# A decoder layer with windowed attention: score blocks per window of 16 tokens, value products over 64-row halves

**Profiler page.** How to read it: one execution, slowest core, us unless ns; L and a number is a source line. 1 busy time by engine, 2 the same in 40 slices (tenths; PEclk the granted TensorE clock), 3 DMA queues, 4 the chain that set the end, 5 groups by cost and what they waited for, 6 DMA issues and landing times.

```text
span 1775.9 us, 36923 instructions
## 1 busy us (share of the span) xinstructions
PE 1635.2 (92%) x12279; PEld 1314.4 (74%) x12310; DVE 1140.6 (64%) x2091; ACT 1027.2 (58%) x1716; POOL 1174.5 (66%) x892
## 2 busy tenths in 40 slices
PE   5369999999999999999999999999999999999997
PEld 4257778777777877777777777877777787777775
DVE  5247585766758666675766758576675856667643
ACT  2235656565566555656555565656556656565654
POOL 4556676666667667676766667676666766666665
PEclk9579999999999999999999999999999999999999
DMA  2310010100001000000100001010000100000000
GB/s 74 103 30 7 2 27 2 20 7 12 14 0 26 0 19 8 9 17 0 23 3 16 11 8 19 0 20 7 13 14 0 26 0 19 7 1 17 0 6 7
DMA packets 105557, 26.27 MB, mean 15 GB/s; under 512 B 81906, under 2 KB 103348, under 8 KB 105524
## 3 DMA queue, kind: packets, MB, share of 16 engines
q1 hardware_dynamic: 104288, 25.41, 6.4%
q10 hardware_dynamic: 1236, 0.44, 0.1%
HBM read 13.22 MB, written 4.19 MB: 10 GB/s over the span
## 4 chain that ended last, share of the span: by engine, by line
PE 61%; issue 16%; POOL 12%; ACT 5%; DVE 3%; SPq 2%; ACTq 1%; DMA 0%; POOLq 0%; DVEq 0%
PE pair L395 9%; PE ring L548 9%; POOL hL L1072 9%; PE ring L550 8%; PE ring L549 8%; PE y_ps L548 5%; PE y_ps L549 4%; PE y_ps L550 4%; PE pair L476 2%; PE ring L543 2%; PE pair L393 1%; DVE late L887 1%; ACT hH L723 1%; ACT L675 1%; SPq L345 1%
## 5 line engine op out<-in xcount | busy, mean ns | idle before, releaser
L1072 POOL TENSOR_TENSOR hL<-sh,hH 128x512 fp32r<-128x512 f32 x512 | 660.3, 1291 | 443.0 <-ACT hH L723 443.0
L758 ACT ACTIVATE sh<-ring 128x512 f32<-128x512 f32 x512 | 306.6, 599 | 450.3 <-PE ring L550 441.0
L983 DVE TENSOR_TENSOR sh<-sh,ring 128x512 f32<-128x512 f32 x512 | 347.0, 680 | 251.6 <-PE ring L550 242.3
L723 ACT CAST hH<-sh 128x512 fp32r<-128x512 f32 x512 | 313.6, 612 | 56.4 <-DVE sh L983 51.7
L548 PE MATMUL ring<-x2H,wH 128*128 128x512 f32 x512 | 219.1, 428 | 26.2 <-ACT sh L758 15.4
L548 PE MATMUL y_ps<-hH,wH 128*128 128x512 f32 x512 | 225.4, 440 | 17.9 <-POOL hL L1072 17.9
L548 PE MATMUL ring<-xsH,wH 128*128 128x512 f32 x512 | 219.4, 428 | 0.0
L395 PE MATMUL pair<-late,qo 128*128 128x128 f32 x1152 | 191.3, 312 | 17.8 <-ACT vS L669 14.8
L550 PE MATMUL y_ps<-hH,wL 128*128 128x512 f32 x512 | 201.9, 394 | 0.0
L549 PE MATMUL y_ps<-hL,wH 128*128 128x512 f32 x512 | 201.8, 394 | 0.0
L550 PE MATMUL ring<-xsH,wL 128*128 128x512 f32 x512 | 201.6, 394 | 0.0
(11 more groups left out here) (135 smaller groups left out, 2736.7 us busy)
## 6 DMA issues: line engine op xcount, KB each, us to landing
Vst<-vS SPq DMA_DIRECT2D x448, 16.0 KB, 1.8
x_in<-in_x SPq DMA_DIRECT2D x16, 256.0 KB, 3.0
out<-yo SPq DMA_DIRECT2D x16, 256.0 KB, 2.3
sh<-in_w_gate SPq DMA_DIRECT2D x8, 256.0 KB, 3.5
Vst<-vS SPq DMA_DIRECT2D x128, 5.5 KB
sh<-in_w_up SPq DMA_DIRECT2D x8, 256.0 KB, 2.9
sh<-in_w_down SPq DMA_DIRECT2D x8, 256.0 KB, 2.9
ctx_in<-in_ctx SPq DMA_DIRECT2D x16, 115.5 KB
```

The lines of the kernel that those rows point to most:

```text
L723: sc.copy(hH[:, n % 2, :], sh[:, n % 4, :]).then_inc(hH_ready, 1)
L758: sc.activation(sh[:, n % 4, :], ring[GATE_BANK[n % FC]][:, :], ACT.Silu).then_inc(silu_ready, 1)
L983: ve.tensor_tensor(sh[:, n % 4, :], sh[:, n % 4, :], ring[UP_BANK[n % FC]][:, :], ALU.mult)\
L1072: po.tensor_tensor(hL[:, n % 4, :], sh[:, n % 4, :], hH[:, n % 2, :].bitcast(F32), ALU.subtract)\
```

**Old kernel.**

| | before |
|---|---|
| time, median of 3 runs | 1777.07 us (1776.94 to 1777.91) |
| the profiled execution | 1777.75 us, span 1775.9 us |
| PE busy | 1635.2 us (92%), 12279 instructions |
| DVE, ACT, POOL busy | 1140.6, 1027.2, 1174.5 us |
| POOL L1043, scaling of the probabilities | 64 x 2134 ns |
| PE idle in L476 until DVE L887 (transposes) | 22.6 us, 19 times |
| PE idle in L476 until the DMA of Vst | 10.4 us, once |
| PE idle in L548 until POOL hL / ACT sh | 17.9 / 15.4 us |
| PEclk, granted TensorE clock | 1.00 from 120 us on, 0.82 and 0.58 in the first two 60 us |

**Reference program.**

```python
def _chunk_attention(x, Wq, bq, Wk, bk, Wv, bv, chunk):      # chunk = 16
    xr = x.reshape(B * nC, chunk, D)                         # after padding
    q, k, v = (heads(_linear(xr, W, b)) for ...)             # (B*nC, 16 heads, 16, 8)
    attn = softmax(einsum('bhqd,bhkd->bhqk', q, k) * SCALE, axis=-1)
    return einsum('bhqk,bhkd->bhqd', attn, v) ...
...
x = layernorm(x + (local_out + atrous_out) @ Wo.T + bo)
x = layernorm(x + cross_attention(x, ctx_768))
x = layernorm(x + expert_ffn(x))                             # 8 experts, dense, F = 512
```

**Change tried.** Scores: each block's two windows become two products of 64 query columns by 64 key columns, written to the lower and upper 64 partitions of PSUM; no pair of different windows is formed, and the mask with its matmul is gone. All that follows handles half the elements, two sequences at a time. Values: the value product runs over 64 rows (one window) at a time, alternating between two PSUM banks, one for local and one for dilated blocks, in four phases a group; ScalarE and VectorE add the banks (`oc`, `ot`). `Pt` holds all four sequences. `Vst` is laid out by way of DRAM (`v_loc`, `v_atr`), 7 + 24 DMA issues a group in place of 40. `hH` has four buffers in place of two. The table `AT` is new, and SyncE now follows one too.

```diff
-        Pt = late[:, :].rearrange("p (s g j k) -> p s g j k", s=2, g=NQ, j=NBLK)
+        Pt = late[:, :].rearrange("p (b j v w k) -> p b j v w k", b=T, j=NBLK, v=2, w=2)
...
-        hH = sb("hH", [P, 2, 512], F32R)
+        hH = sb("hH", [P, 4, 512], F32R)
...
-        def tokens(view, j):
+        def keys(view, j, s):
             if j < NLOC:
-                return view[..., BLK * j:BLK * (j + 1)]
...
+                return view[..., BLK * j + CHUNK * s:BLK * j + CHUNK * (s + 1)]
+            at = j - NLOC + DIL * CHUNK * s if j < NLOC + DIL else j - NLOC - DIL + DIL * BLK + s
+            return view[..., at:at + DIL * (CHUNK - 1) + 1:DIL]
...
+                    elif name == "vs":
+                        sp.wait_ge(vS_ready, g + 1)
+                        for j in range(NLOC):
+                            sp.dma_start(v_loc[j].rearrange("b k c -> k b c"), vS[BLK * j:BLK * (j + 1)])\
+                                .then_inc(rows_out, 16)
...
+                                if which == "L":
+                                    sp.dma_start(Vst[own, 0:NLOC, :, y, :].rearrange("p j b c -> p (j b) c"),
+                                                 v_loc[:, :, CHUNK * s:CHUNK * (s + 1), cut]
+                                                 .rearrange("j b k c -> k (j b) c")).then_inc(vloc_in, 16)
...
-                def scores(bank, operands):
-                    nc_pe.matmul(bank, mrow[:, :], mcol[:, :], start=True, stop=False)
-                    for n, (q, k) in enumerate(operands):
-                        ins = nc_pe.matmul(bank[:, n * P:(n + 1) * P], q, k, start=False, stop=(n == len(operands) - 1))
+                def scores(bank, b, j, q):
+                    for s in range(WIN):
+                        ins = nc_pe.matmul(bank[BLK * 2 * s:BLK * 2 * (s + 1)], q[s], keys(Kq[:, :, b, :], j, s),
+                                           start=True, stop=True)
                     return ins
...
-                        for j, p, dst in blocks:
-                            for q in range(NQ):
-                                ins = nc_pe.matmul(dst[BLK * q:BLK * (q + 1)], Vcol[:, b, j, q, :], p[:, q],
-                                                   start=(b == 0 and j == 0), stop=(b == T - 1 and j == NBLK - 1))
...
+                        for b in range(2 * p, 2 * p + 2):
+                            local = [(phase, j, BLK * j + CHUNK * phase, 1, CHUNK) for j in range(NLOC)]
+                            s = 1 - phase
+                            far = [(s, NLOC + r, r + DIL * CHUNK * s, DIL, CHUNK) for r in range(DIL)]
+                            for j, r, half in ((NLOC + DIL, 0, 0), (NLOC + DIL, 1, 1), (NBLK - 1, 2, 1)):
+                                if half == s:
+                                    far.append((s, j, DIL * BLK + r, DIL, len(atrous_half(r))))
+                            for n in range(max(len(local), len(far))):
+                                for x in range(QUAD):
+                                    for bank, blocks in ((0, local), (1, far)):
+                                        if n < len(blocks):
+                                            s, j, at, step_, k = blocks[n]
+                                            rows = slice(CHUNK * QUAD * s, CHUNK * QUAD * (s + 1))
+                                            at += b * P
+                                            ins = nc_pe.matmul(
+                                                t[BLK * x:BLK * (x + 1), bank, at:at + step_ * (k - 1) + 1:step_],
+                                                Vcol[rows, b, j, x], Pt[rows, b, j, x // 2, x % 2, 0:k],
+                                                start=True, stop=True)
...
-                if n or not first:
-                    act.wait_ge(down_done, NCH * f + n - 1)
-                sc.copy(hH[:, n % 2, :], sh[:, n % 4, :]).then_inc(hH_ready, 1)
+                if n >= 4 or not first:
+                    act.wait_ge(down_done, NCH * f + n - 3)
+                sc.copy(hH[:, n % 4, :], sh[:, n % 4, :]).then_inc(hH_ready, 1)
...
+                    elif name == "ot":
+                        dve.wait_ge(oL_ready, g + 1)
+                        ve.tensor_tensor(oT, pair[PAIR["av"]][:, 1, :].rearrange("p (b t) -> p b t", b=T), oT, ALU.add)\
+                            .then_inc(oT_ready, 1)
```

More of the change, by code:

```diff
@@ L45 @@
 EPS = 1e-5
-MASKED = -1e30
 BANK = 512
 SBLK = 8
+WIN = 2
 C_ID = 0
 C_HEADV = C_ID + P
-C_HEADQ = C_HEADV + HEADS
+C_HEADQ = C_HEADV + NQ
 C_KEEP = C_HEADQ + QUAD
-C_MROW = C_KEEP
-C_MCOL = C_MROW + P
-C_ALL = C_MCOL + BANK
+C_ALL = C_KEEP
 def block_tokens(j):
@@ L73, in constants @@
     c[:, C_ID:C_ID + P] = np.eye(P)
[L74 to L80, removed]
-    return c
-JOBS = ["xt", "qk", "vn", "sc_last"] + [f"sc{b}" for b in range(T)]
-JOBS += ["av", "kv", "wo", "x1t", "qx", "sx", "pt", "ax", "x2t", "rt"]
+    head = p[:, None] // HD
+    c[:, C_HEADV:C_HEADV + NQ] = np.arange(NQ)[None] == head // 8 * 2 + head % 2
+    c[:, C_HEADQ:C_HEADQ + QUAD] = np.arange(QUAD)[None] == head // 2 % 2 * 2 + head // 4 % 2
+    return c
+JOBS = ["xt", "qk", "vn", "sc_last", "sc0", "sc1", "av", "kv", "wo", "x1t", "qx", "sx", "pt", "ax", "x2t", "rt"]
 assert len(JOBS) % 2 == 0
@@ L90 @@
 DONE_PER = len(JOBS) // 2
-LOC_DMAS = NLOC * QUAD
-ATR_DMAS = (DIL + 3) * QUAD
+LOC_DMAS = WIN * QUAD
+ATR_DMAS = 2 * WIN * QUAD
+ROW_DMAS = NLOC + DIL
 def atrous_half(r):
@@ L139 @@
 GATE_BANK, UP_BANK, XS_BANK = (0, 2, 2, 1), (1, 0, 0, 2), 1
-DVE_ATT_LINKS = 26
+DVE_ATT_LINKS = 22
 DVE_FFN_LINKS = 3
@@ L239, in build_decoder @@
-        x2T = views[7]
-        Vx = views[8][0:LC, :].rearrange("p (b d) -> p b d", b=T)
+        views = [big[:, TOK * n:TOK * (n + 1)] for n in range(5)]
+        assert T * NBLK * NQ * CHUNK <= 4 * TOK + T * LC
+        x1T, QxT = views[0], views[1].rearrange("p (b t) -> p b t", b=T)
+        PxT = views[0][0:LC, :].rearrange("p (b t) -> p b t", b=T)
+        r1, r2, x1 = (views[n].rearrange("p (b d) -> p b d", b=T) for n in (2, 1, 3))
+        x2T = views[2]
+        Px = big[:, 4 * TOK:4 * TOK + T * LC].rearrange("p (b k) -> p b k", b=T)
@@ L241, in build_decoder @@
+        Vx = big[0:LC, 4 * TOK + T * LC:].rearrange("p (b d) -> p b d", b=T)
         x2 = sb("x2", [P, T, P])
-        cst_in = big[:, 0:C_ALL - C_KEEP]
-        smax = sb("smax", [P, SBLK * NQ])
-        prec = sb("prec", [P, 2, NQ * NBLK])
+        smax = sb("smax", [P, 2 * SBLK * NQ])
+        prec = sb("prec", [P, 2 * NQ * NBLK])
         bst = sb("bst", [P, T, 6])
@@ L300, in walk, with no_ffn @@
                     run_att("piece", (n,))
-        def tokens(view, j):
+        def no_ffn(n, place):
+            pass
+        def keys(view, j, s):
             if j < NLOC:
-                return view[..., BLK * j:BLK * (j + 1)]
[L306 to L311, removed]
+                return view[..., BLK * j + CHUNK * s:BLK * j + CHUNK * (s + 1)]
+            at = j - NLOC + DIL * CHUNK * s if j < NLOC + DIL else j - NLOC - DIL + DIL * BLK + s
+            return view[..., at:at + DIL * (CHUNK - 1) + 1:DIL]
         block = stack.enter_context(nc.Block())
@@ L317, in _ @@
         def _(sp):
-            for dst, src in ((cs[:, :], cst[:, 0:C_KEEP]), (cst_in, cst[:, C_KEEP:C_ALL]),
+            for dst, src in ((cs[:, :], cst[:, 0:C_KEEP]),
                              (cols[:, 0:1], bq), (cols[:, 1:2], bk), (cols[:, 2:3], bv),
@@ L324, in _, with load, load_piece @@
                 sp.dma_start(dst, src).then_inc(params_in, 16)
[L326 to L329, removed]
+            def load(g):
                 sp.dma_start(x_in[:, :, :], x[bass.ds(g * T, T)].rearrange("b t d -> t b d")).then_inc(x_loaded, 16)
                 sp.dma_start(ctx_in[:, :, :], ctx[bass.ds(g * T, T)].rearrange("b t d -> t b d")).then_inc(ctx_loaded, 16)
-            def store(f):
-                sp.wait_ge(out_ready, f + 1)
-                sp.dma_start(out[bass.ds(f * T, T)].rearrange("b t d -> t b d"), yo[:, :, :]).then_inc(out_stored, 16)
[L337 to L360, removed]
+            def load_piece(n):
                 m, e = n // E, n % E
@@ new lines, in run_att, with step @@
+            def run_att(g, first=False, last=False, before=None):
+                def step(name, args):
+                    if name == "xl" and not last:
+                        sp.wait_ge(pair_done[PAIR["xt"]], done_at("xt", g))
+                        sp.wait_ge(xb_ready, 2 * g + 1)
+                        load(g + 1)
+                    elif name == "vs":
[3 more added lines that the diff above has]
+                                .then_inc(rows_out, 16)
+                        for r in range(DIL):
+                            n = len(range(r, P, DIL))
+                            sp.dma_start(v_atr[r, :, 0:n].rearrange("b k c -> k b c"), vS[r:P:DIL]).then_inc(rows_out, 16)
+                    elif name == "vd":
+                        which, = args
+                        if which == "L":
```

(162 more changed lines are left out.)

142 lines of the change are left out of this document (46 added, 96 removed), and 33 rows, old and new, of the table AT.

**Effect.** The kernel now needs 6.4% more time.

The changed kernel takes 1890.86 us (median of 4 runs, 1887.31 to 1893.40) against 1777.37 us before: 1.0637 times as long, 95% interval 1.0619 to 1.0655. The forecast was 1717 us.

What follows compares the result with a forecast made beforehand. TensorE was taken to bound the kernel, busy 277 of 288 us; 33 (mask) + 46 (score overlap) - 40 (value instructions) + 21 (transposes' wait) = 60 us less, 1717 us, range 1660 to 1782 us.

Steps and rivals of the forecast that it cites:

- 256 more value instructions: Value products per group, 288 to 544 instructions: at 14 ns each 122 us in place of 82, 40 us more.
- the sum: Whole kernel: 33 + 46 - 40 + 21 = 60 us less, giving 1717 us.
- the strongest way to the other side: Narrow matmuls cost 17.9 ns regardless of columns, score halves do not overlap: 1797 us; chance of slower 0.16.
- 33 us for the mask: TensorE's mask matmul removed: 0.23 us, nine times a group, 33 us saved over 16 groups.
- 46 us for overlap: Score products on TensorE: narrow ones on different output partitions overlap, 82 us in place of 128, 46 us less.
- The factor 0.64: Ratio 17.9 to 28 ns, taken from narrow value products and applied to the scores: 128 us becomes 82.
- 128 us from one row of eight instructions: Score level before: 1152 instructions at 0.89 us for eight, 128 us when they run in a row.
- The wait for the two-deep transposes: Value product's wait for transposes, 1.39 us in the turn shown, should go: 15 turns, 21 us saved.
- The four buffers of hH change little: More buffers for hH: claimed to change little, with no time of its own in the forecast.
- GpSimd's halved work: Halved work of softmax, scaling and transposes: brings little by itself, as POOL is near 197 of 288 us.

**Why the prediction was wrong.**

**The main cause.** TensorE's loop body grew from 1655 to 2298 instructions and is fetched anew in each turn, ten packets of 16 KB, where the kernel before fetched nothing in its steady turns. TensorE pauses some 3 us at each back edge and 1.9 to 2.7 us behind the value products, and mostly runs at the lower clock for a while after; each of the 23 pauses of the steady turns has a packet of instructions under way, and ends 1.2 to 1.9 us behind it. A kernel with the same stages, in which the dilated value products gave way to fewer, wider matmuls that keep TensorE longer (2.5 us a turn for 1.4), and whose body was placed so that it stays, took 1759.9 us: 131 us less than the changed kernel's 1890.9, more than the whole loss of 113.5 us. That fetching by itself costs time, whatever the products, is shown by position alone. The body of that kernel had been moved by 64 idle instructions ahead of TensorE's work; without them the kernel fetched nine packets a turn and took 1818.3 us, 58 us more. The kernel before, its loop body untouched and moved by 192 instructions, went from 1776.9 to 1862.4 us, of which 18 us are the added instructions' own. The 131 us hold a second part, the pause behind the dense run of small products. It vanished even in a kernel that still fetched everything, with the dilated products of one sequence of four replaced, and that one took 1834.2 us, 57 us less than the changed one.

**The step that failed.** The prediction said that TensorE's instructions and the waits between them are what counts, and priced 256 more value instructions by their duration, 40 us. Their duration was no trouble: a turn spends 6.2 us on them in place of 5.2. What they cost is place in the instruction memory, and that had no term in the sum, nor in the strongest way to the other side (1797 us, by slower products). The row that would have warned was on the page before: 19 packets of instructions in 1776 us, where the 14 turns of a loop fetched anew would need over a hundred (156 in the changed kernel). So the loop lived in the engine's memory, and its length was a budget.

**Scores: right in the difference, low in both levels.** Forecast were 33 us for the mask and 46 us for overlap; a turn's scores and mask went from 11.4 to 6.2 us, 83 us over 16 groups. The factor 0.64 for narrow products that overlap held: with nine mask matmuls at 0.23 us taken off, the scores took 9.3 us a turn before, and 6.2 / 9.3 is 0.66. Their level was too low, 128 us from one row of eight instructions at 0.89 us. Other rows of eight took 1.38 to 1.54 us, and 16 turns come to 149 us before and 99 us after (forecast 82 us).

**Value products: direction right, size too high.** 40 us were forecast at 14 ns an instruction. The turns show 11.4 ns (6.2 us for 544) and 1.0 us more each, 16 us.

**The wait for the two-deep transposes: the number is luck.** The page had it at 22.6 us, it is gone from TensorE's waits, and 21 us were forecast. But the 1.39 us that the forecast took for the wait of one turn is the time of the transposes themselves; TensorE waited 0.37 us there. In the steady turns, from 300 to 1600 us, the wait was 4.5 us in all (12 times, 0.4 us at most). 17.7 of the 22.6 us fell into the first 320 us.

**"The four buffers of hH change little", and GpSimd's halved work taken as bringing little: wrong, a second step that failed.** Nothing in the sum stood for the new order of GpSimd's list. Waits of the down product for hL rose from 17.9 to 92.4 us although GpSimd's busy time fell by 70 us. The order did it: a scaling that waits 3.95 us for VectorE stands ahead of the next hL. With three of GpSimd's steps placed elsewhere and nothing else changed, the changed kernel took 1833.0 us, 58 us less; without the fetching the same move was worth 32 us (1759.9 to 1728.0).

**The sum.** With both costs taken away the kernel took 1728.0 us, 49 us less than before, near the forecast 60. That is near, but not the sum confirmed: the replaced products take 1.1 us a turn more than those left out, and the transposes' wait was mostly not there to be saved. What the sum left out, 131 and 32 us, was worth over twice the forecast gain. That kernel does not compute the dilated value products; the complete change in a body short enough to stay was not tried.

The Trainium skill, Advanced Engine Details and Errata, section ISA Cache, gives 128 KB of instruction memory for TensorE, in lines of 16 KB, 256 instructions each. The packets here agree, all 16 KB in the steady part, and a body of 2298 instructions would by that figure need 144 KB, an estimate. The section adds that there are only two lines. The kernel before goes against that: its body, an estimated 103 KB by the same figure, ran 12 turns without one packet. The Trainium skill, Runtime: NRT & Kernel Launch, section Instruction fetch mechanics, says that a long kernel need not fit and that crossing a block is mostly hidden, and that a taken branch out of the window stalls. The traces agree on the branch, 3 us at each back edge. They agree on most crossings, as of ten packets a turn only two come with a pause; but the crossing among small matmuls cost 1.9 to 2.7 us a turn.

**What to carry to other kernels.**

A steady loop whose page shows nearly no instruction packets has a length budget: count the instructions of the busiest engine's body, fp32 passes and weight loads included, before work is cut into more, smaller matmuls. A body near the limit can be pushed out by code that merely stands ahead of it, so after any edit look at the instruction queue's line first, and try moving the loop before blaming the edit. In a list worked in order, a step that may wait belongs behind the short one that the critical engine needs, however idle its engine is. And a piece of the chain of waits is the time of the work that ended a wait; how long the engine waited stands in its own row.

**What the runs showed of the hardware.**

The position of a loop in the program decided 58 us with 64 instructions: 1759.9 us against 1818.3 for the kernel whose dilated value products gave way to one wider matmul for each sequence and phase. All eleven kernels fit one reading in their later turns; it was not shown by itself: packets in a turn are the 256-instruction blocks that the body touches and one more fetched ahead, and the body stays when these are at most eight. It needs one number that was fitted and not measured: each loop must begin 48 to 53 instructions later than the count of the built program says. By the reading the body of 1655 touches seven or eight blocks depending on its place, 1754 likewise, 2298 nine at best. The body of 1786, with two wide matmuls as replacement, can touch seven only if it begins within six instructions of a block's start. Its nine runs took 1783.5 to 1857.5 us, and in the one that was profiled the packets ended only in the fifth turn; why it settles late is open.

A pause of 1.9 to 3.5 us at a back edge or behind the value products was followed by a low-clock stretch in 22 of 23 cases in the changed kernel. Between 300 and 1600 us there were 26 such stretches in it and 12 in the kernel before when its loop was moved by 192 instructions, none when the loop stayed in place or, in the kernels with the replacement, when 64 instructions ahead of it let it stay. Score products that are independent and lie on separate partitions overlap about as much as forecast: those of 64 columns took 6.2 us for 144, 43 ns each, against about 130 ns (9.3 us for 72, the mask's matmuls taken off) for those of twice the columns over all 128 partitions: a third, where half the columns alone would make it half.
